# A delta-rule recurrence and a mixture of experts: two phases against one pipeline of 18 steps

**Trace summary.** The page is one execution under the profiler, slowest core; times in us unless marked ns, Lnnn a source line. Parts: engine busy times, 40 slices in busy tenths (PEclk is TensorE's granted clock), DMA queues, the critical chain, the costliest instruction groups (busy, mean ns, idle before and its releaser), DMA issues.

```text
span 489.1 us, 12370 instructions; the slowest of 8 cores (485.9 to 489.1 us)
## 1 busy us (share of the span) xinstructions
PE 400.7 (82%) x4234; PEld 330.5 (68%) x4234; DVE 387.0 (79%) x954; ACT 374.2 (77%) x935; POOL 326.3 (67%) x345
## 2 busy tenths in 40 slices
PE   0747779896699767889999999999999999997663
PEld 0636668795489545678777877777877887775541
DVE  2247886757958377999999999999999999987541
ACT  2764657787576547899999999999999999989630
POOL 3854698987874163563788988988898896474201
PEclk9978999998899589999999999999999999999966
DMA  8897227653400213302305236235352300000000
GB/s 217 285 328 274 88 95 251 204 208 114 166 2 2 63 27 108 109 11 100 64 5 142 54 109 152 48 106 153 55 123 43 65 3 2 1 3 1 1 0 23
DMA packets 11404, 46.54 MB, mean 95 GB/s; under 512 B 1320, under 2 KB 3792, under 8 KB 7248
## 3 DMA queue, kind: packets, MB, share of 16 engines
q1 hardware_dynamic: 10048, 41.05, 26.5%
q0 software_dynamic: 1296, 4.72, 5.8%
HBM read 50.19 MB, written 0.29 MB: 103 GB/s over the span
## 4 chain that ended last, share of the span: by engine, by line
issue 24%; POOL 19%; DMA 12%; DVE 4%; PE 4%; ACT 1%; POOLq 1%; DVEq 0%
DMA w_hi<-in_wattn 12%; POOL y_rms L1125 3%; POOL E_strict_beta L1076 3%; POOL identity_beta L1068 3%; POOL k_weighted L1092 2%; POOL k_weighted_hi L1093 2%; POOL M_lo L1111 1%; POOL y_unit L1131 1%; DVE conv L77 1%; POOL A_lo L1105 1%; DVE neg_P L1388 1%; POOL w_lo L1059 1%; DMA decay_rows<-decay_scratch 1%; POOL y L1119 1%; PE b_X L1606 1%
## 5 line engine op out<-in xcount | busy, mean ns | idle before, releaser
L1219 ACT CAST X_XT<-b_X 128x512 f16<-128x512 f32 x192 | 114.2, 595 | 15.7 <-PE b_X L1606 13.4
L312 POOL TENSOR_TENSOR expert_lo<-expert_raw,expert_hi 128x512 f16<-128x512 f32 x64 | 76.1, 1200 | 24.0 <-ACT expert_hi L383 23.7
L1388 DVE TENSOR_TENSOR neg_P<-b_P,level_masks 128x256 f16<-128x256 f32 x192 | 75.8, 395 | 17.1 <-PE b_P L1593 15.0
L1606 PE MATMUL b_X<-neg_P,X_XT 128*128 128x128 f16 x320 | 53.2, 220 | 8.3 <-DVE neg_P L1388 8.3
L1593 PE MATMUL b_P<-X_XT,A_hi 128*128 128x128 f16 (+1 forms) x384 | 51.2, 215 | 7.8 <-DVE neg_P L1388 4.2
L561 DVE TENSOR_TENSOR hidden_lo<-hid_ps,hidden_hi 128x256 f16<-128x256 f32 x64 | 26.7, 420 | 38.6 <-ACT hidden_hi L403 36.3
L396 ACT ACTIVATE hid_ps<-hid_ps,b 128x256 f32<-128x256 f32 x64 | 28.9, 452 | 32.9 <-PE hid_ps L717 32.1
L1606 PE MATMUL b_X<-X_XT,neg_P 128*128 128x128 f16 x320 | 52.9, 219 | 0.0
L1059 POOL TENSOR_TENSOR w_lo<-w_raw,w_hi 128x512 f16<-128x512 f32 x36 | 41.3, 1161 | 14.4 <-DMA w_hi<-in_wattn 14.2
L383 ACT CAST expert_hi<-expert_raw 128x512 f16<-128x512 f32 x64 | 38.7, 613 | 13.6 <-DMA expert_raw<-in_wffn 13.4
L1119 POOL TENSOR_TENSOR y<-o_chunk,silu_z 128x256 f32<-128x256 f32 x16 | 11.6, 726 | 54.2 <-DVE o_chunk L1423 54.2
(11 more groups left out here) (279 smaller groups left out, 1462.2 us busy)
## 6 DMA issues: line engine op xcount, KB each, us to landing
expert_raw<-in_wffn SPq DMA_DIRECT2D x16, 1024.0 KB, 7.6
w_raw<-in_wattn SPq DMA_DIRECT2D x16, 1024.0 KB, 8.5
w_hi<-in_wattn POOLq DMA_DIRECT2D x9, 512.0 KB, 6.2
decay_rows<-decay_scratch SPq DMA_DIRECT2D x16, 256.0 KB, 5.7
w_lo<-in_x SPq DMA_DIRECT2D x1, 1792.0 KB, 22.0
level_masks<-in_nmask SPq DMA_DIRECT2D x1, 448.0 KB, 11.5
small_inputs<-in_small SPq DMA_DIRECT2D x1, 265.0 KB, 4.3
x_tok<-in_x SPq DMA_DIRECT2D x1, 256.0 KB, 3.0
```

The lines of the kernel that those rows point to most:

```text
L312: g.tensor_tensor(wl[:, u % (2 * ERING), cols], raw[:, u % URING, cols], wh[:, u % (2 * ERING), cols], ALU.subtract).then_inc(s_lo, 1)
L1219: a.copy(XX[(k + 1) % 2][:, u], b_X[:, u]).then_inc(s_X[ch], 1)
L1388: v.tensor_tensor(nP[:, 2 * ch:2 * ch + 2, 0:width(k)], src, S["nmask"][:, k:k + 1, 0:width(k)].to_broadcast([P, 2, width(k)]), ALU.mult). ...
L1606: grow = lambda a, lhs, rhs: mm(side(a), lhs, rhs, start=False, stop=True, skip_group_check=True)
```

**Starting point.**

| | us |
|---|---|
| median of 3 runs | 493.16 (491.79 to 494.32) |
| the profiled execution | 491.0 |
| its span, slowest core | 489.1 |
| TensorE busy | 400.7 (82%) |
| VectorE busy | 387.0 (79%) |
| ScalarE busy | 374.2 (77%) |
| GpSimd busy | 326.3 (67%) |

**Reference program.**

```python
xn = layernorm(x)                                     # (8, 256, 256)
# attention: 16 key heads, each with two value heads, 128 wide
conv = silu(causal_conv4(xn @ W_qkv.T))               # q, k, v
q, k = l2norm(q), l2norm(k)
beta = sigmoid(xn @ W_b.T)
decay = exp(-exp(A_log) * softplus(xn @ W_a.T + dt_bias))
for t in range(256):                                  # for every value head
    state = state * decay[t]
    delta = (v[t] - k[t] @ state) * beta[t]
    state = state + outer(k[t], delta)
    o[t] = q[t] @ state
y = o * silu(xn @ W_z.T)
y = y * rsqrt(mean(y * y) + 1e-6) * norm_w
s = y @ W_out.T
# experts: 8, the two best of softmax(gelu(xn @ rw1) @ rw2)
for e in range(8):
    Ye = gelu(xn @ w1[e] + b1[e]) @ w2[e] + b2[e]
    Ce = gelu(b1[e]) @ w2[e] + b2[e]
    for k in range(2):
        out += active[e, k] * wgt[k] * where(idx[k] == e, Ye, Ce)
return x + s * silu(out)
```

**Change tried.** Both phases become one pipeline of 18 steps. A step works on three heads at once (lags 0, 1, 2) and on half an expert: four hidden chunks, and, in every other step, the second product of an expert and its bias-only part. Step 1 also holds the transposes and routers of the seven other sequences, steps 1 and 3 the choice of experts.

- q and k are projected with channels on the partitions and stay so: the four transposes to tokens and the four back go, and with them the normalisation of the tokens. Sums of squares come from products with a column of ones; the norms go into beta, the right side and the epsilon of the output's norm.
- The second chunk gets its share of the first by a cross block of similarities (128 x 2 x 128 for each value head), in place of the state.
- The output is made transposed (`outT`), so its four transposes go; it meets float32 weights `wos` in one float32 product, and its root mean square is applied after.
- The inverse's product B and its growth are both accumulated in PSUM, and one mask serves all four units of a level (128x512 in place of two of 128x256).
- The rounded expert and head weights come from a casting DMA of GpSimd's queue, in place of copies by ScalarE and VectorE.

```diff
-            def qk_to_tokens(x):
-            def to_channels(x):
-            def state(x):
-            def on_state(x):
-            def y_T(x):
+            def square_sums(x):
+                for m in range(2):
+                    for ch in range(2):
+                        last = mm(b_qk[:, 2 * m + ch:2 * m + ch + 1], sq[:, m, ch * P:(ch + 1) * P], ones[:, 0:1], start=True, stop=True)
...
+            def cross(x):
+                ready(pe, s_Dl[0], x.j)
+                ready(pe, s_Cl, x.j)
+                for w in range(2):
+                    for m, (a, d) in enumerate(((Ch, Dh), (Cl, Dh), (Ch, Dl))):
+                        last = mm(b_s[:, 2 + w, :], a[x.p][:, w, 1, :], d[0][:, w, :], start=(m == 0), stop=(m == 2))
+                last.then_inc(s_cr, 1)
...
+            def level(x, k):
+                n = x.j * NLEV + k
+                ready(pe, s_nP, n)
+                old = XX[k % 2]
+                if k < NLEV - 1:
+                    wd = width(k + 1)
+                    for w in range(2):
+                        before(pe, s_X, 2 * n - 1 + w) if k else None
+                        for u in range(2 * w, 2 * w + 2):
+                            left = old[:, u, 0, :] if k else Ah[x.p][:, u, :]
+                            last = mm(b_B[:, u, 0:wd], left, nP[:, u, 0:wd], start=False, stop=(k == NLEV - 2), skip_group_check=True)
+                    last.then_inc(s_B, 1)
...
+                        elif k < NLEV - 2:
+                            last = mm(b_X[:, u].rearrange("p a t -> p (a t)"), nP[:, u, :], old[:, u].rearrange("p a t -> p (a t)"),
+                                      start=False, stop=False, skip_group_check=True)
...
+            def out(x, w):
...
+                for ch in range(2):
+                    last = mm(rows(b_z)[:, ch, :], yT[x.p][:, w, ch * P:(ch + 1) * P], wos[:, x.p, w * H:(w + 1) * H], start=True, stop=True)
+                last.then_inc(s_out, 1)
...
+            def step(s, at_lag):
+                counts(s)
+                tail_rows(s)
+                pair_transposes(s, 0)
+                at_lag(0, project_z)
+                product(s, 0)
+                at_lag(2, solve, 0)
                 at_lag(0, project_qk)
...
+                at_lag(1, level_start)
+                at_lag(2, residual, 0)
+                at_lag(1, level, 0)
+                at_lag(2, correct, 0)
+                pair_transposes(s, 1)
+                at_lag(0, project_v)
+                product(s, 1)
+                at_lag(2, cross)
+                product(s, 2)
+                at_lag(1, level, 1)
+                product(s, 3)
...
+                at_lag(2, solve, 1)
...
+                at_lag(1, level, 2)
+                at_lag(0, square_sums)
...
+                at_lag(2, residual, 1)
...
+                bias_only(s)
+                at_lag(2, correct, 1)
+                pair_transposes(s, 8)
+                at_lag(1, level, 3)
+                hidden(s, 0)
+                at_lag(0, v_to_tokens)
+                at_lag(2, outputs)
+                tail_product(s)
+                at_lag(1, level, 4)
+                hidden(s, 1)
+                at_lag(2, y_square_sums)
+                hidden(s, 2)
+                at_lag(2, out, 0)
+                at_lag(1, level, 5)
+                hidden(s, 3)
+                at_lag(2, out, 1)
+                at_lag(0, similarities)
+                at_lag(0, cross_similarities)
+                at_lag(1, level, 6)
```

The lists of ScalarE and VectorE take the expert's work in the same way; ScalarE's has two silu stages, the silu of z and four gelus in each step:

```diff
+                at_lag(0, silu_z)
...
+                at_lag(0, silu, 0)
...
+                at_lag(0, silu, 1)
+                tail(s)
+                pair_hi(s, 7)
+                at_lag(2, D_lo, 1)
+                at_lag(1, grow, 3)
+                hidden(s, 0)
+                at_lag(2, y_square)
+                hidden(s, 1)
+                at_lag(1, grow, 4)
+                hidden(s, 2)
+                pair_hi(s, 8)
+                at_lag(0, v_tok)
+                hidden(s, 3)
```

More of the change, by code:

```diff
@@ L24 @@
 OW = 2 * H
[L25 to L35, removed]
+LAG = 2
+PARTS = 4
+HPARTS = 3
+PART = 512
+W1 = KH * I
+HRAW = 2
+HRING = 3
+ERAW = 2
+ERING = 4
+FIRST = 0
+CHUNKS = 4
+OWN_STEP = 1
+PAIR_STEP = 1
+PAIR_SLOTS = 9
+ROUTE_STEP = 3
+W2 = 64
 SMALL = P + KH * 64 + KH * P + NE + NE + 1 + 1
-ROUTE_EXP = 3
-ROUTE_STEPS = ROUTE_EXP + 16
-GATE_STEPS = ROUTE_STEPS + 3
+OWN_OPS = 2 + 8 + 6 + 4
+OTHER_OPS = 2 + 8 + 6 + 2
@@ L40 @@
 CORES = 8
[L44 to L56, removed]
@@ L188, in front_phase @@
[L188 to L193, removed]
+        biasr = sb("bias_only_rows", [NE, H])
+        b2r = sb("b2_rows", [NE, H])
+        gateT = sb("gates_T", [NE, 2, N])
@@ new lines, in build @@
+        s_silu = [sem(f"silu{i}") for i in range(2)]
+        s_sz = sem("z_silu")
+        s_sq = sem("qk_squared")
+        s_qkh = sem("qk_hi_ready")
+        s_vt = sem("v_tok_copied")
+        s_Ah = sem("A_hi_ready")
+        s_Mh = sem("M_hi_ready")
+        s_Ch = sem("cross_hi_ready")
+        s_X = sem("inv_BT_XT_copied")
+        s_Rh = [sem(f"R_hi_ready{i}") for i in range(2)]
+        s_Dh = [sem(f"D_hi_ready{i}") for i in range(2)]
+        s_Dl = [sem(f"D_lo_ready{i}") for i in range(2)]
@@ L354, in _ @@
+            drive(step)
         @block.scalar
@@ L445, in _, with hidden @@
-            for half in range(2):
-                act.wait_ge(S["s_cv"][half], 1)
-                conv_silu(nc, S, half).then_inc(S["s_silu"][half], 1)
+            def hidden(s, i):
+                n = chunk(s, i)
+                if n is None:
+                    return
+                ready(act, s_hid, n)
+                spare(act, s_gl, n, 2)
+                a.activation(g32[:, n % 2], hid_ps, ACT.Gelu, bias=b1[:, n:n + 1]).then_inc(s_g32, 1)
+                before(act, s_prod, n // IC)
+                act.wait_ge(s_g32, n + 1)
+                a.copy(gh[:, n % IC], g32[:, n % 2]).then_inc(s_gh, 1)
@@ new lines, in route, with newest @@
+            def route(s):
+                if s == OWN_STEP:
+                    act.wait_ge(s_r, 2)
+                    a.activation(own.shifted[:], own.shifted[:], ACT.Exp).then_inc(s_ex, 1)
+                if s == ROUTE_STEP:
+                    act.wait_ge(s_r, OWN_OPS + 2)
+                    a.activation(oth.shifted[:], oth.shifted[:], ACT.Exp).then_inc(s_ex, 1)
+            def newest(x, half):
+                ready(act, s_raw[half], x.j)
+                if x.j == 0 and half == 0:
+                    act.wait_ge(s_c2, 64)
+                spare(act, s_silu[half], x.j)
+                for m in range(2 * half, 2 * half + 2):
+                    n = x.j * 16 + m * 4 + 3
+                    ins = a.activation(cv[:, m, :], raw_ps[half][:, m % 2 * T:(m % 2 + 1) * T], ACT.Copy, scale=cw[:, n:n + 1])
+                ins.then_inc(s_t3[half], 1)
@@ L449, in _ @@
+            drive(step)
+            ready(act, s_tail, 0)
+            a.activation(accf[:], accf[:], ACT.Silu).then_inc(s_sg, 1)
         @block.vector
@@ L706, in hidden @@
[L706 to L715 removed]
+                ready(pe, s_xl, p)
+                before(pe, s_lgc, p)
+                if p == 1:
+                    pe.wait_ge(s_g32, chunk(PAIR_STEP - 1, CHUNKS - 1) + 1)
@@ new lines, in router, with logits, pair_logits @@
+                hi, lo = (xh, xl) if p == 0 else (xoh, xol)
+                project(hid_ps, (rw1h, rw1l), P, hi, lo).then_inc(s_h1, 1)
+            def logits(p):
+                ready(pe, s_h1c, p)
+                for t in range(NT):
+                    last = mm(logit_ps[:, t], h1[:, p % 2, t * P:(t + 1) * P], rw2, start=True, stop=True)
+                last.then_inc(s_lg, 1)
+            def pair_logits(s, i):
+                q = pair_slot(s, i)
+                if q is not None and q >= 3:
+                    logits(q - 2)
@@ new lines, in pair_transposes, with pair_router, beta_cols @@
+            def pair_transposes(s, i):
+                q = pair_slot(s, i)
+                if q is not None and q < NPAIR:
+                    transposes(q)
+            def pair_router(s, i):
+                q = pair_slot(s, i)
+                if q is not None and 2 <= q <= NPAIR:
+                    router(q - 1)
+            def beta_cols():
+                ready(pe, s_d, 8)
+                for t in range(NT):
+                    last = nc.tensor.transpose(col_ps[:, t, :], gb[:, t * P:(t + 1) * P], ident[0:W2, 0:W2])
+                last.then_inc(s_ct, 1)
@@ new lines, in counts, with hidden @@
+            def counts(s):
+                if s != ROUTE_STEP + 1:
+                    return
+                pe.wait_ge(s_r, OWN_OPS + OTHER_OPS)
+                pe.wait_ge(s_cst, 6)
+                pe.wait_ge(s_g32, chunk(s - 1, CHUNKS - 1) + 1)
+                mm(count_ps, ones[:], own.cnt[:], start=True, stop=False)
+                mm(count_ps, ones[:], oth.cnt[:], start=False, stop=True).then_inc(s_cnt, 1)
+            def hidden(s, i):
+                n = chunk(s, i)
```

(77 more changed lines are left out.)

2293 lines of the change are left out of this document (1023 added, 1270 removed).

**Outcome.** The edit cost 5.8% of the run time.

The kernel after takes 520.63 us (median of 4; 518.69 to 522.44), the kernel before beside it 492.5 us: a ratio of 1.058, 95% interval 1.054 to 1.062. The change makes it 5.8% slower, outside the predicted range and on the other side. Ratios and rows leave out executions in which cores of one die ran at a lower clock than the rest: one of two with 48 useless matmuls in a step (537.4 us) and one of four of the kernel before with four sequences left out (492.1 us).

The account below looks back on a forecast made before the run. TensorE was taken as the bound: 22.2 us of work, 24.7 us a full step with waits. 14 full steps 346 us, start 27, step 0 22, step 1 38, choice of experts 8, end 33: 474 us, range 448 to 510.

Parts of the forecast that it names:

- the choice of experts: In step 3, picking the active experts was put at 8 us extra.
- the 14 full steps: Steps 2 to 15, each with three heads and half an expert: 24.7 us a step, 346 us without the 8 us extra.
- the start: Time up to step 0, put at 27 us because the first 20 us of before did little.
- steps 0 and 1: First two pipeline steps: 22 us, then 38 us with seven sequences to transpose and route.
- the last two steps and the tail: The two steps that empty the pipeline and what follows them, put at 33 us.
- the sum from busy times: Full step sized from each engine's work: TensorE 22.2 us, VectorE about 19.5, ScalarE 20, GpSimd about 18.5.
- With the waits of fixed orders: Full step: waits on four nearly full engines with fixed instruction orders lift TensorE's 22.2 us to 24.7.
- Two loads of 1.28 us a step: ScalarE in a full step: two table loads of 1.28 us if silu and gelu have separate tables, within its 20 us.
- The way to the other side: Full steps: one expert bank and the output chain stall TensorE; 27.5 us a step, 513 us total; slower given 0.25.

**Why the prediction was wrong: busy times summed at full clock, and the ends sized without their chains.**

The main cause of the measured outcome: the rewritten heads need 24.8 to 26.4 us in most steps by themselves (23.45 in the best), where a step of before took 17.88. With every expert left out the kernel still took 511.5 us, 18 us more than the complete kernel before (493.7 beside it) and only about 10 us less than the complete kernel after (520.6). TensorE's own work in such a step is about 17 us, as it was before (16.74). The rest is 4.1 to 4.4 us in which it stands idle, 1.1 before, and 3.5 to 5.0 us that it loses because it runs for 7 to 10 us at half its clock. The experts' work fills such time: an even step of the whole kernel, 25.58 us, holds 24.9 us of TensorE's work at full clock. So the merge did hide the experts, whose phase filled most of the 166 us ahead of attention. But the 14 full steps cost 118 us more than 14 steps of before, and that is more than the 64 us by which they begin sooner and the 27 us saved at the end.

The forecast had allowed for most of these longer steps. It put 27 us on the start, 22 and 38 on steps 0 and 1, 354 on the 14 full steps (24.7 each, and 8 for the choice of experts) and 33 on the last two steps and the tail, 474 together. The span was 516.9, 42.9 more: the start was 9.7 shorter, steps 0 and 1 24.9 longer, the full steps 14.6 longer and the end 13.1 longer. The step that failed is the sum from busy times. A full step was TensorE's work at full clock and 2.5 us for waits: its half clock was put at nothing, without a reason. And the 93 us for steps 0 and 1 and the end stood there without a chain worked out; these took 131.0. TensorE stood at half clock for 124 us of the span, 48 before: 48 us in steps 0 and 1, 25 in the end, and the rest in odd full steps.

Point by point:

- "TensorE has 22.2 us of work in a step, VectorE 19.5, ScalarE 20, GpSimd 18.5; TensorE is the bound, and with waits I take 24.7." The work was sized well. An even step has 24.9 us of TensorE work and an odd one about 20.6, a mean of 22.8; VectorE has 19.1, ScalarE 21.0, GpSimd 18.1. The two steps shown take 25.8 us on the mean, a miss of 15 us over the run. In an even step TensorE is the bound, as forecast (24.88 of 25.58 us). In an odd step it isn't: 4.3 us less work, and the step is 25.99 us, since 3.4 us are lost at half clock and 2.0 us are idle. That the mean comes near 24.7 is partly luck: the waits were put too high (2.5 us; 0.7 and 2.0 measured) and the clock at nothing. Where the expert's second product was spread over both steps and the clock stayed full, a step took 24.5 us, close to the forecast.
- "With the waits of fixed orders." The forecast didn't ask what the heads alone would need in their new form, three in flight with all the stages of a head in three steps, where five were in flight in five steps before. The longest of a head's chains, the seven levels of its inverse, took 19.7 us over two steps before, with VectorE at 17.47 of 17.88 us; after, it stretches over 24.4 of 25.58 us, all in one step. That the levels by themselves set the step is not shown, and the run without experts speaks against it: in one of its steps the levels stood 1.3, 1.9 and 1.8 us behind stages of the other heads. A run that shortened the oldest head's solve took 0.6 us off the step at an equal clock, of which 0.55 is TensorE's busy time, and left 4.4 us idle as before, so that chain alone is not it either.
- Half the clock was in no term. Equal work shows the price: with 48 useless matmuls added to the heads alone a step took 24.60 us at full clock and 27.29 at a mean of 0.87; with the second product spread over both steps 24.54 against 25.98 at 0.93. Spreading the product, which adds no work to TensorE, kept most steps near 24.5 us and took the kernel from 1.058 to 1.036 of before. The Trainium skill, "TensorE: Matmul & The Clock Gate", Part 1, says that "the default state is throttled, and activity releases the throttle". The trace agrees in kind: an odd step with 24 useless matmuls more took 24.05 us at full clock, without them 25.99 at 0.87.
- "The start 27 us, step 0 22, step 1 38." Together 87 forecast, 102.2 measured. The start was shorter (17.3), steps 0 and 1 longer (32.1 and 52.8). Step 1, with the seven other sequences, was put 16 us over step 0, 2.3 for each. But each is a chain in which TensorE waits for its logits, its hidden channels and its transposed remainder in turn (0.36, 1.02 and 1.27 us in one): leaving four out took 18.3 us off step 1 and saved 18.7 us of the whole, 4.7 each, and 11 us in the kernel before, 2.8 each, where chunks of experts stood between them.
- "The last two steps and the tail 33 us": 46.1. There is no expert left to fill them, and the clock was 0.73. No run separates the two. (The 8 us for the choice of experts were about right: steps 3 and 4 took 32.2 and 27.3 us, 8 more than two of the others.)
- "Two loads of 1.28 us a step, if silu and gelu have separate tables." They came, 32 of 1283 ns, and were free: with silu in gelu's place ScalarE did 2.4 us less in a step, and the kernel took 522.15 us, no less than with them. The Trainium skill, "ScalarE: Activation LUTs", "What ACT_TABLE_LOAD costs", gives about 1283 ns for a load and about 1380 ns of drain beside it; the trace agrees on the first and not on the second: ScalarE is idle for 0.3 us before 16 loads, and the 2.4 us that went with two loads are no more than the loads themselves.
- The way to the other side that I named, 27.5 us a step because the bank of the expert and the output chain stall TensorE's list, isn't what happened: TensorE stood idle for 0.7 and 2.0 us in the full steps shown, which took 25.6 and 26.0.

What the trace shows of a wait in an odd step, in the kernel after (start us, us, engine, line, what, [idle before <-releaser]):

```profile
297.76 0.48 DVE L1091 SCALAR_TENSOR_TENSOR x_other<-v_tok,k_norm,solve_ps 128x256 f32<-128x256 f32 x1 [0.17 <-PE solve_ps L1490]
299.06 0.63 ACT L684 ACTIVATE conv_silu<-conv 128x512 f32<-128x512 f32 x1 [0.18 <-DVE conv L1006]
299.59 0.39 ACT L748 CAST R_hi<-x_other 128x256 f16<-128x256 f32 x1
300.04 0.29 PE L1468 MATMUL solve_ps<-R_hi,XT_final 128*128 128x128 f16 x2 [1.12 <-ACT R_hi L748]
```

The oldest head's right side is ready at 298.24. ScalarE's list has its copy behind the silu of the newest head, which waits for its convolution, so the copy starts at 299.59 and TensorE stands for 1.12 us. The fixed lists tie three heads together in this way. Behind this wait TensorE's clock fell: it was busy for 0.59 us of the 2.12 from 298.90 to 301.02, and for the next 6.8 us the granted clock is 0.50.

What stays open: which of the ties between heads the 4 us of idle time in the heads' step come from; no run changed the order of the lists or moved the levels. How much of the excess of steps 0 and 1 and of the end is the clock and how much their chains, beyond the other sequences, is open, and so is why the clock stayed full in some odd steps and fell in others of equal work.

**What to carry to other kernels.**

Before work is merged into a pipeline to fill its gaps, measure the pipeline alone in its new form: here it was slower without the filling than the whole kernel had been with everything. The largest busy time bounds a step from below only. Split a measured step into TensorE's work at full clock, what it loses at half clock and what it stands idle, and give the forecast a term for each, in the first and last steps above all, where there is little to fill the waits. If the dense filling must alternate, spread it: half a product in each step was worth 2% here, at no change of the work.

**What the runs showed of the hardware that I hadn't expected.**

- Useless TensorE work made a step shorter: 25.99 us at clock 0.87 without, 24.05 at 1.00 with 24 matmuls more.
- The length of a step hardly followed TensorE's work: 24.84 to 26.36 us with about 17 us of it, 25.58 with 24.9, because the first lost 3.5 to 5.0 us at half clock and 4.1 to 4.4 idle, the second nothing and 0.7. The busy time hides that, since work at half clock is shown as 20.4 to 22.2 us busy; it has to be read beside the granted clock.
- The granted clock stayed full or fell for steps of the same instructions (24.60 against 27.29 us), so one step is not enough to read a step's cost from.
